# Layer normalization over rows instead of over columns in a five-layer graph network

**Profile.** One profiled execution on the slowest core, in us unless ns is written; L12 is line 12 of the kernel. 1 busy time (PEld: TensorE's weight loads), 2 busy tenths in 40 slices (PEclk: granted clock), 3 DMA queues, 4 the chain that ended last, 5 costly groups with the idle time before them and its releaser, 6 DMA issues.

```text
span 4374.7 us, 78111 instructions
## 1 busy us (share of the span) xinstructions
PE 4139.7 (95%) x29527; PEld 2076.5 (47%) x29528; DVE 2188.5 (50%) x5162; ACT 1261.0 (29%) x1979; POOL 2772.5 (63%) x2739
## 2 busy tenths in 40 slices
PE   1499999999999999999999999999999999999998
PEld 0244444444444455555545554544555555555554
DVE  5588888888888322222225555553233232333434
ACT  1677777777777300000001111110000000000000
POOL 0376666666666067777747676755777774777774
PEclk9799999999999999999999999999999999999999
DMA  4466666666666777777787777787777779777675
GB/s 58 115 200 211 213 212 206 207 207 213 208 212 215 220 222 216 214 214 215 218 238 212 209 212 210 209 230 215 214 214 211 224 215 255 205 203 205 203 210 151
DMA packets 1001672, 900.99 MB, mean 206 GB/s; under 512 B 271620, under 2 KB 945456, under 8 KB 1001201
## 3 DMA queue, kind: packets, MB, share of 16 engines
q1 hardware_dynamic: 870544, 741.36, 56.4%
q0 software_dynamic: 74880, 115.33, 10.3%
q10 hardware_dynamic: 55874, 39.22, 3.2%
HBM read 742.55 MB, written 153.10 MB: 205 GB/s over the span
## 4 chain that ended last, share of the span: by engine, by line
PE 77%; POOL 8%; DVE 5%; issue 5%; DMA 3%; ACT 1%; SPq 1%; ACTq 0%; DVEq 0%; POOLq 0%
PE dense_sum L1716 21%; PE pair L1716 14%; PE dense_sum L1747 12%; PE pair L1707 8%; PE pair L1747 8%; POOL row_parts L675 7%; PE window L1540 2%; PE window L1546 2%; PE conv L1628 2%; DVE work L1422 1%; PE conv L1631 1%; PE pair L1546 1%; PE pair L1628 1%; PE window L1551 1%; DMA counts<-matrix 1%
## 5 line engine op out<-in xcount | busy, mean ns | idle before, releaser
L1716 PE MATMUL dense_sum<-counts,parts 128*128 128x448 fp8e4 x5880 | 1377.9, 354 | 9.0 <-DMA counts<-matrix 6.3
L675 POOL DMA_INDIRECT row_parts<-table_a,index_held x928 | 967.2, 1042 | 497.0 <-issue 291.5
L675 POOL DMA_INDIRECT row_parts<-table_b,index_held x928 | 966.4, 1041 | 475.8 <-issue 368.2
L926 ACT CAST counts<-pair 128x784 fp8e4<-128x784 f32 x1120 | 882.9, 814 | 270.8 <-PE pair L1707 244.3
L1716 PEld LDWEIGHTS dense_sum<-counts,parts 128*128 128x128 bf16 x5880 | 554.5, 98 | 547.2 <-issue 101.3
L1716 PE MATMUL pair<-counts,parts 128*128 128x448 fp8e4 x3920 | 790.7, 353 | 0.0
L1422 DVE TENSOR_SCALAR work<-iota_x,work 128x392 bf16<-128x392 f16 x2240 | 643.4, 340 | 152.5 <-PE pair L1707 149.7
L1707 PE MATMUL pair<-work 128*128 128x392 bf16 x2240 | 655.3, 335 | 28.0 <-ACT counts L926 14.7
L1747 PE MATMUL dense_sum<-counts,parts 128*64 128x448 fp8e4 x5880 | 663.2, 358 | 0.0
L724 POOL DMA_INDIRECT row_parts<-table_x,index_held x464 | 526.0, 1134 | 126.9 <-issue 124.2
L1716 PEld LDWEIGHTS pair<-counts,parts 128*128 128x128 bf16 x3920 | 363.3, 98 | 406.3 <-issue 92.3
(11 more groups left out here) (201 smaller groups left out, 2840.4 us busy)
## 6 DMA issues: line engine op xcount, KB each, us to landing
counts<-matrix SPq DMA_DIRECT2D x700, 784.0 KB
matrix<-counts SPq DMA_DIRECT2D x140, 784.0 KB, 3.9
row_parts<-table_a,index_held POOLq DMA_INDIRECT x928
row_parts<-table_b,index_held POOLq DMA_INDIRECT x928
work<-deg_dram ACTq DMA_DIRECT2D x56, 224.0 KB
work<-dinv_dram ACTq DMA_DIRECT2D x56, 224.0 KB
edge_in<-in_edge_attr_dram SPq DMA_DIRECT2D x195, 64.0 KB
table_a<-turned_parts SPq DMA_DIRECT2D x56, 168.0 KB
```

What stands on the lines that cost most here:

```text
L675: pool.indirect_dma_start(out=row_parts[:, k, j, :], out_offset=None, in_=tables[layer], in_offset=bass.IndirectOffsetOnAxis(ap=of_tile(j) ...
L926: act.copy(to[:, :, :, i, :], pair_bank[number % 2][:, :, 0:COLUMNS].rearrange("p i (b c) -> p i b c", c=SPAN), saturate=False).then_inc(S ...
L1716: pe.matmul(dense_of(layer, batch), parts[:, c * CHUNK + i, 0:2 * D], counts_of(slot, i), start=first, stop=False)
```

**Timings so far.**

- median of 3 runs: 4378.96 us
- the profiled execution's own time: 4376.55 us
- its span: 4374.7 us
- PE busy: 4139.7 us (95%)
- POOL busy: 2772.5 us (63%)
- DVE, ACT busy: 2188.5 us (50%), 1261.0 us (29%)
- chain that ended last: PE 77%, POOL 8%, DVE 5%, issue 5%, DMA 3%
- mean granted TensorE clock: 0.989

**Computes.**

```python
h = relu(conv(x, W1, b1)); h = relu(conv(h, W2, b2))
x = layernorm(x + conv(h, W3, b3))               # over the 64 features, eps 1e-5
# then two normalized graph convolutions, norm = dinv[src] * dinv[dst], dinv = 1/sqrt(deg + 1)
h = relu(segment_sum((x @ U1)[src] * norm, dst) + c1)
x = layernorm(x + segment_sum((h @ U2)[src] * norm, dst) + c2)
```

**Change tried.** Both normalizations work on rows. In LN1 and LN2 the residual sum goes straight into `h_stage` and is transposed at step 1. DVE then takes, on [112 nodes, 4 x 64], the sum over the free axis (`tensor_reduce`), the centred rows, their squares and the sum of these; ACT takes the root of 112 x 4 variances; DVE the reciprocal of 112 x 4 numbers and the product. `centre` and `variance` are gone from PE. LN2's rows are then stored. In LN1 the rows are also multiplied by dinv in row form (`node_dinv`, turned once at position 8 of LN1 from `deg_rows`, which SP loads in layer 1), and PE turns the normalized rows back at step 3 (`turn_back`, four transposes), ACT copies them to `edge_resid`. `STORE_STEP` becomes 5 for LN1 and 3 for LN2.

```diff
-    STORE_STEP = (4, 3, 6, 4, 6)
+    STORE_STEP = (4, 3, 5, 4, 3)
+    NODE_DEGREES_AT = 8
@@ PE @@
-                            LN1: {0: convolve, 1: centre, 2: variance, 4: turn_result},
+                            LN1: {0: convolve, 1: turn_result, 3: turn_back},
-                            LN2: {0: convolve, 2: centre, 3: variance, 5: turn_result}}[layer]
+                            LN2: {0: convolve, 1: turn_result}}[layer]
+                def turn_back(n, k, nodes):
+                    reach_alone(pe, S["new_rows"], n + 1)
+                    for q in range(TURNS):
+                        ins = pe.transpose(conv[bank[k]][0:D, q * TURN:(q + 1) * TURN], turned[:, k, q, :],
+                                           ident[0:TURN, 0:TURN])
+                    ins.then_inc(S["back_ready"], 1)
@@ ACT @@
-                            LN1: {-2: load_degree, 1: clear_sums, 2: square_and_loaded_root, 3: deviation,
-                                  5: part_high, 6: part_mid},
+                            LN1: {-2: load_degree, 1: clear_and_loaded_root, 2: deviation,
+                                  3: part_high, 4: resid_and_part_mid},
-                            LN2: {-2: load_degree, 3: square, 4: deviation, 6: rows}}[layer]
+                            LN2: {-2: load_degree, 2: deviation}}[layer]
+                def hold_resid(n, k, nodes):
+                    reach(act, S["back_ready"], n + 1)
+                    act.copy(edge_resid[D:2 * D, nodes], conv[bank[k]][0:D, 0:BATCH]).then_inc(S["new_resid"], 1)
@@ DVE @@
-                        LN1: {1: residual, 2: inverse_root, 3: normalize, 5: part_rest, 6: part_low},
+                        LN1: {1: residual, 2: centre_rows, 3: normalize, 4: rest_and_own, 5: part_low},
-                        LN2: {1: scale_and_residual, 4: last_result}}[layer]
+                        LN2: {1: scale_and_residual, 2: centre_rows, 3: last_rows}}[layer]
+                def centre_rows(n, k, nodes):
...
+                    dve.tensor_reduce(row_stats[:, k, 0, :], rows, AX.X, ALU.add).then_inc(S["row_sum"], 1)
...
+                    dve.scalar_tensor_tensor(out=turned[:, k, :, :], in0=stat(k, 0), scalar=-1.0 / D, in1=rows,
+                                             op0=ALU.mult, op1=ALU.add).then_inc(S["rows_centred"], 1)
...
+                    dve.tensor_tensor(rows_in[k], turned[:, k, :, :], turned[:, k, :, :], ALU.mult
+                                      ).then_inc(S["rows_squared"], 1)
...
+                    dve.tensor_reduce(row_stats[:, k, 1, :], rows_in[k], AX.X, ALU.add).then_inc(S["squares_summed"], 1)
+                def norm_rows(n, k, done):
...
+                    dve.reciprocal(row_stats[:, k, 3, :], row_stats[:, k, 2, :]).then_inc(S["rstd_ready"], 1)
...
+                    dve.tensor_tensor(turned[:, k, :, :], turned[:, k, :, :], stat(k, 3), ALU.mult).then_inc(done, 1)
                 def normalize(n, k, nodes):
+                    norm_rows(n, k, S["new_rows"])
...
+                    dve.tensor_tensor(rows_in[k], turned[:, k, :, :],
+                                      node_dinv[:, :, bass.ds(batch, 1)].to_broadcast((TURN, TURNS, D)), ALU.mult
+                                      ).then_inc(S["rows_scaled"], 1)
+                    inverse_root(n, k, nodes)
@@ SP @@
-                    if layer == LN1 and q - plan.start[batch] == 3:
+                    if layer == LN1 and q - plan.start[batch] == 4:
                         sp.wait_ge(S["dinv_ready"], n + 1)
+                        if (layer, q) == (LN1 - 1, POSITIONS // 2):
+                            load_deg_rows(sp)
```

More of the change, by code:

```diff
@@ L772, in hold_degree @@
                     reach(act, S["own_ready"], base + n - 1)
-                    if not way.uneven:
-                        reach(act, deg_stored[k], 16 * (n // 2))
+                    if layer == 0:
+                        reach_alone(act, deg_stored[k], (n // 2 if isinstance(n, int) else (n - k) // 2) * 16)
+                    elif isinstance(n, int):
+                        act.wait_ge(deg_stored[k], 16 * HALF)
                     act.copy(d_stage[:, k, :], side[bank[k]][:, 0:BATCH]).then_inc(S["deg_held"], 1)
@@ L851, in part_mid @@
                 def part_mid(n, k, nodes):
                     reach(act, S["part_rest"], base + n + 1)
[L853 to L859, removed]
+                    rest = rows_in[k] if layer == LN1 else turned[:, k, :, :]
@@ L870, in stages, with node_roots @@
                         GCN1: {1: root_and_clear, 2: gcn_relu, 3: part_high, 4: part_mid},
-                        LN2: {1: degree_root, 3: square, 4: deviation, 6: rows}}[layer]
+                        LN2: {1: degree_root, 2: deviation}}[layer]
+            def node_roots():
+                act.wait_ge(S["nodes_turned"], 1)
+                act.activation(node_dinv[:, :, :].rearrange("p q b -> p (q b)"), side[0][0:TURN, 0:TURNS * BATCHES],
+                               ACT.Sqrt, bias=shift[0:TURN, 0:1]).then_inc(S["node_root"], 1)
@@ L1341, in part_rest, with last_rows @@
+                def last_rows(n, k, nodes):
+                    norm_rows(n, k, S["rows_ready"])
                 def part_rest(n, k, nodes):
+                    rows = side[bank[k]][0:TURN, 0:TURNS * D].rearrange("p (q d) -> p q d", d=D)
+                    of, to = (rows_in[k], rows_in[k]) if layer == LN1 else (rows, turned[:, k, :, :])
                     reach(dve, S["part_high"], base + n + 1)
-                    dve.tensor_tensor(turned[:, k, :, :],
-                                      side[bank[k]][0:TURN, 0:TURNS * D].rearrange("p (q d) -> p q d", d=D),
-                                      turned_parts[:, k, :, 0:D], ALU.subtract).then_inc(S["part_rest"], 1)
+                    dve.tensor_tensor(to, of, turned_parts[:, k, :, 0:D], ALU.subtract).then_inc(S["part_rest"], 1)
@@ L1347, in part_low @@
                 def part_low(n, k, nodes):
                     reach(dve, S["part_mid"], base + n + 1)
-                    dve.tensor_tensor(turned_parts[:, k, :, 2 * D:3 * D], turned[:, k, :, :],
+                    rest = rows_in[k] if layer == LN1 else turned[:, k, :, :]
+                    dve.tensor_tensor(turned_parts[:, k, :, 2 * D:3 * D], rest,
                                       turned_parts[:, k, :, D:2 * D], ALU.subtract).then_inc(S["rows_ready"], 1)
@@ L1611, in degree @@
                         reach(pe, S["added"], first_adds(PLANS[0].order[n]))
-                    reach_alone(pe, S["part_rest"] if layer < LN2 else S["rows_ready"], base + way.freed(layer, n))
+                    reach_alone(pe, S["rows_ready"] if layer in (LN1, LN2) else S["part_rest"], base + way.freed(layer, n))
                     pe.matmul(side[bank[k]][:, 0:BATCH], deg_row[:, :], edge_resid[0:WIDE, nodes],
@@ L1635, in side_free @@
                 def side_free(n):
-                    reach(pe, S["part_rest"] if layer < LN2 else S["rows_ready"], base + way.freed(layer, n))
+                    reach(pe, S["rows_ready"] if layer in (LN1, LN2) else S["part_rest"], base + way.freed(layer, n))
                 def degree_and_convolve(n, k, nodes):
@@ L1640, in degree_and_convolve @@
                     convolve(n, k, nodes)
-                def centre(n, k, nodes):
-                    reach(pe, S["scaled"], sq + n + 1)
-                    pe.matmul(conv[bank[k]][:, 0:BATCH], center, r_stage[D:2 * D, k, :],
-                              start=True, stop=True).then_inc(S["centered"], 1)
-                    if layer == LN1 and way.uneven:
-                        degree(n, k, nodes)
-                def variance(n, k, nodes):
-                    reach(pe, S["squared"], sq + n + 1)
-                    if way.uneven:
-                        reach(pe, S["deg_held"], base + n + 1)
-                    else:
-                        side_free(n)
-                    pe.matmul(side[bank[k]][:, 0:BATCH], mean, q_stage[D:2 * D, k, :],
-                              start=True, stop=True).then_inc(S["variance"], 1)
+                def turn_back(n, k, nodes):
[4 more added lines that the diff above has]
+                    ins.then_inc(S["back_ready"], 1)
                 def turn_result(n, k, nodes):
                     reach_alone(pe, S["result_ready"], base + n + 1)
-                    if not way.uneven and layer in (1, GCN1):
+                    if way.uneven and layer in (LN1, LN2):
+                        reach_alone(pe, S["deg_held"], base + n + 1)
+                    elif not way.uneven and layer:
                         side_free(n)
+                    if layer == LN1 and isinstance(n, int) and n == 0:
+                        pe.wait_ge(S["node_root"], 1)
                     for q in range(TURNS):
```

165 lines of the change are left out of this document (105 added, 60 removed).

**Forecast.** TensorE was taken to bound LN1 and, narrowly, LN2; gathers GCN1. LN1 -37, GCN1 -6, LN2 -26 and the end -6 sum to -75 us: from 4376.55 to 4301.6, plus 2.4 for the median, 4304 us; range 4278 to 4334.

**After the run.** The kernel now needs 1.8% less time.

The changed kernel takes **4302.08 us** (median of 4 runs, 4296.03 to 4304.08) against 4381.98 us before on the same chip: a ratio of **0.9818, 95% interval 0.9804 to 0.9832**, 80 us less. The profiled execution's span is 4299.9 us against 4374.7. So the profiled executions, in which the layers are compared, are 75 us apart and the medians 80: the kernel before was profiled in an execution 5 us faster than its median. The time was forecast to 2 us; its terms were not.

What follows compares the result with a forecast made beforehand.

Steps and rivals of the forecast that it cites:

- Part 1: TensorE in LN1 and LN2: removed matmuls save 106 us, LN1's transposes add 11; net -40 in LN1, -49 in LN2.
- Part 2: LN1: TensorE stays the bound, 10 us above the gathers, with 3 us allowed for waits; -37 us.
- The floor: Least length of a layer: time to first gather, 638 us of gathers as in GCN1, and what follows the last.
- waits for DVE at `turn_back`: Sign in LN1 that the prediction is wrong: TensorE waits for DVE before turning normalized rows back.
- Part 3: GCN1: the earlier store of LN1's rows starts its first gather about 6 us earlier; the gather-bound layer gains that, -6 us.
- Part 4: LN2: gathers become the limit at 686 us, with 8 us added by new DVE operations; -26 us, not -49.
- GpSimd's waits for TensorE: Sign in LN2 that the prediction holds: these waits fall from 33 us to near 0.
- The end: Last dense matmul to last store: a shorter chain takes 8.9 us instead of 15.1; -6 us.
- The sum: Whole kernel: the terms for LN1, GCN1, LN2 and the end add to -75 us, giving 4304 us.
- The rival in which GpSimd keeps up: 638 us is no floor; LN1 gains 40 and LN2 49 us, -101 in all, 4278 us; chance 0.12.
- the one in which DVE holds gathers for their full length: New DVE operations in LN1 and LN2 each delay gathers 0.42 us; -38 us, 4341 us; chance 0.2 including around 4325.
- The slower one: LN1: turn_back waits for a DVE reciprocal of 2.95 us in every batch, 83 us, 4387 us; chance 0.04.

Runs made afterwards that it cites:

- store6: Changed kernel with LN1's rows stored at step 6 again instead of 5: 4316.1 us, ratio 0.9832.
- after_again: Changed kernel, unchanged, run once more for the spread of layer lengths (the second execution): 4305.9 us, ratio 0.9820.
- recip_late: Changed kernel with LN1's reciprocal of the degrees moved to step 4, behind part_rest, and SP's dinv store to step 5: 4300.5 us, ratio 0.9793.
- the padding: Changed kernel with extra fp32 matmuls of 448 columns per batch: one in GCN1, 4303.9 us, or two in LN2, 4326.9 us.
- after: The changed kernel itself, in its first profiled execution: 4302.08 us median, ratio 0.9818.
- pad_ln2: Changed kernel with two more fp32 matmuls of 448 columns per batch in LN2: 4326.9 us, ratio 0.9884.
- dve_two: Changed kernel with six more DVE products of 112 x 256, two SBUF inputs each, per batch in LN2: 4325.0 us, ratio 0.9858.
- dve_reduce: Changed kernel with six more DVE reductions of 112 x 256 to 112 x 4 per batch in LN2: 4311.6 us, ratio 0.9826.

**Why the prediction was right, and where it was not.**

**Part 1, TensorE's work: right.** Four `turn_back` transposes cost 0.41 us (start to start, median), `centre` and `variance` 0.95 each. A batch's positions in LN1 change by -0.58 us (`centre` goes, `turn_result` comes), -0.95 (`variance`), +0.41 (`turn_back`) and -0.37 (`turn_result` has moved), which is -1.49, the sum's -1.5.

**Part 2, LN1: a term mis-sized.** TensorE's work gave some -38.5 us, and 9.9 us of waits came where 3 had been allowed: 6.0 for gathers, 3.4 for DVE and 0.5 at a transpose. The floor was not what stopped the layer, as GpSimd itself waits 36.8 us for TensorE in it, and the gathers' work fell by 5.3 us (486.0 to 480.8) where 13 had been added. The two long waits for gathers come in the groups that GpSimd began with a pause (last section):

```profile
2477.43 0.95 POOL L695 DMA_INDIRECT row_parts<-table_b,index_held  x1 [5.56 <-issue]
2489.03 0.61 PE L1604 MATMUL pair<-onehot,row_parts 128*128 128x128 bf16 x8 [2.68 <-DMA row_parts<-table_b,index_held]
...
2636.86 0.94 POOL L695 DMA_INDIRECT row_parts<-table_b,index_held  x1 [4.63 <-issue]
2650.04 0.61 PE L1604 MATMUL pair<-onehot,row_parts 128*128 128x128 bf16 x8 [2.45 <-DMA row_parts<-table_b,index_held]
```

The prediction had named waits for DVE at `turn_back` as a sign of being wrong; they came, but in one place. Where the clock falls after such waits (second execution) 5 us more go.

**Part 3, GCN1: the gather came 5.3 us earlier (32.2 us into the layer, 6 forecast), the layer only 2.0 us** in one execution and 8.8 in the other. The step's "gains just that" could not be shown: `store6` was inconclusive. What the first execution loses again stands in the layer: from the first gather's start to the last's are 638.8 us (636.8 before) and behind it 20.3 (19.1). In the other kernels with the same code in GCN1 the former lies between 632.5 (`after_again`) and 641.0 us (`recip_late`), so the 638 us, taken from one trace, vary by more than the 6 us of this step.

**Part 4, LN2: the mechanism right, one term of the floor wrong in sign.** The floor limits LN2, not TensorE: half the gathers, the padding and the faster one-hot form all show it. But I let the gathers' work grow by 4.5 us over GCN1's, and it was 7.7 us below it (476.4 against 484.1 us), so LN2 gained 32 and not 26 us. The trace shows where: counted over 942 ns as above, the gathers that meet a one-hot comparison cost 31.5 us in the changed kernel's LN2, 39.7 in the kernel before and 42.4 in the changed kernel's GCN1 (5, 12 and 21 gathers longer than 1.9 us). The others went from 3.6 to 7.8 us in LN2: there the new operations show, with 4.2 us where 8 were forecast. What decides how the comparisons meet the gathers was not tried. And GpSimd's waits for TensorE fell to 7.5 us, not to near 0.

**The end: right.** From 4288.42, the end of the last dense matmul, to the last store at 4297.53 are 9.1 us, 8.9 forecast; the small chain runs as it was put together:

```profile
4286.91 1.51 PE L1820 MATMUL pair<-counts,parts 128*64 128x448 fp8e4 x14
...
4294.71 0.42 DVE L1321 TENSOR_REDUCE row_stats<-pair 112x4 f32<-112x256 f32 x1 [0.77 <-PE pair L1725]
...
4296.54 0.30 ACT L848 ACTIVATE row_stats<-row_stats,shift 112x4 f32<-112x4 f32 x1 [4.64 <-DVE row_stats L1329]
...
4297.53 0.32 SPq L557 DMA_DIRECT2D out_dram<-turned  x1
```

**The sum** is right to 2 us by luck, because errors cancel: LN1 gave 8.5 us less than forecast and GCN1 4, LN2 6 more, and 6 came from ahead of LN1, which the change does not touch but for one small load. Without these 6 the change gave 69 us in the profiled executions, not 75. The rival in which GpSimd keeps up is refuted (GpSimd's waits for TensorE in LN2 fell from 32.6 to 7.5 us); the one in which DVE holds gathers for their full length too (91 ns of 424). The slower one was real as a mechanism, 22 us when made on purpose, and absent for the reason given.

**What to carry to other kernels.**

Before counting what work taken from the busiest engine is worth, find the second stream's floor in a stage where it already sets the pace, and apply it to each stage by itself: here 106 us of matmuls less 11 us of transposes, 95 us, became 80 us, the end's 6 included, and 93 with half the gathers. Where two streams are close over a stage, allow for waits at single places, here behind a pause of GpSimd and where two batches meet, and for TensorE add what it loses at the lower clock after them. When a stage is bound by gathers on GpSimd, shorten DVE's long operations with two SBUF inputs first: 1211 to 683 ns of one per group gave some 34 us here, and 26 in the kernel before.

**What was not expected of the hardware.**

- A wait of TensorE costs more than itself: in GCN1 19 us of waits came with 20.4 us at half the granted clock, 10 us lost. In LN1 these stretches also make the spread: it lasts 711.4 to 711.6 us in the executions without one (`after`, `pad_ln2`, `dve_two`) and 715.6 to 716.8 in those with 10.2 us of them (`after_again`, `dve_reduce`, `store6`). In GCN1 they explain a part only: `recip_late`, with 10.2 us as `after_again`, takes 693.6 us and that 684.5.
- An fp32 matmul of 448 columns costs 0.95 us as `centre` or `variance`, 0.86 as the convolution of GCN1 and LN2, and 0.75 right ahead of its like.
- GpSimd pauses up to 5.7 us about every 14 groups (112 gathers) at the second gather of a group, in layers 1 to 4 and in both kernels, with nothing that the profile shows to wait for:

```profile
3003.17 0.95 POOL L695 DMA_INDIRECT row_parts<-table_a,index_held  x1 [0.30 <-issue]
3009.20 0.94 POOL L695 DMA_INDIRECT row_parts<-table_a,index_held  x1 [5.08 <-issue]
```

They stand at groups 5, 19, 33 and 47 of GCN1 (at 33 only 1.1 us in this execution) and 3, 17, 31 and 45 of LN2. In GCN1 of the kernel before these pauses are 12 us of the floor. Their cause was not tried.
